# Expert tiles with stationary weights loaded by DMA, and a last feed-forward whose first tiles stand inside the attention ahead of it

**Trace summary.** The page is one execution under the profiler, slowest core; times in us unless marked ns, Lnnn a source line. Parts: engine busy times, 40 slices in busy tenths (PEclk is TensorE's granted clock), DMA queues, the critical chain, the costliest instruction groups (busy, mean ns, idle before and its releaser), DMA issues.

```text
span 527.7 us, 9443 instructions
## 1 busy us (share of the span) xinstructions
PE 457.0 (87%) x3051; PEld 319.8 (61%) x3051; DVE 374.4 (71%) x1359; ACT 280.5 (53%) x890; POOL 214.2 (41%) x242
## 2 busy tenths in 40 slices
PE   3970589999988899998798989998999999799776
PEld 2420489899653476667555645776665665387745
DVE  3799988946567276784567868888564466888576
ACT  2698467630422576661334634664334556888353
POOL 4999996030122720000220363211656566423242
PEclk9665569999999999999969999999999999899999
DMA  7207000000438000000001140000134121100001
GB/s 262 80 1 311 2 2 2 2 1 1 159 111 356 1 2 1 2 1 2 1 0 34 42 119 0 1 2 1 41 108 124 38 81 37 40 2 0 2 0 41
DMA packets 16215, 26.56 MB, mean 50 GB/s; under 512 B 2148, under 2 KB 13604, under 8 KB 15623
## 3 DMA queue, kind: packets, MB, share of 16 engines
q1 hardware_dynamic: 14694, 22.93, 12.6%
q0 software_dynamic: 1472, 3.03, 1.7%
HBM read 21.14 MB, written 6.81 MB: 53 GB/s over the span
## 4 chain that ended last, share of the span: by engine, by line
PE 64%; DVE 13%; POOL 11%; ACT 5%; issue 4%; DMA 2%; SPq 0%; ACTq 0%; DVEq 0%; POOLq 0%
PE bank L1992 5%; PE bank L270 3%; PE bank L1055 3%; PE bank L2366 3%; PE bank L792 3%; PE bank L1101 3%; PE bank L1082 3%; PE bank L2009 3%; PE bank L2332 2%; PE bank L706 2%; PE bank L1725 2%; DVE arenaB L440 2%; PE bank L263 2%; PE bank L1698 2%; PE bank L874 1%
## 5 line engine op out<-in xcount | busy, mean ns | idle before, releaser
L270 PE MATMUL bank<-in_ctx 128*128 128x512 f32 (+2 forms) x130 | 43.1, 461 | 0.0
L219 POOL TENSOR_SCALAR rtmp<-mv 128x4 f32<-128x4 f32 x12 | 3.0, 253 | 96.3 <-DVE mv L198 77.7
L2095 POOL DMA_INDIRECT ys_scratch<-arenaB,home x30 | 28.9, 964 | 19.0 <-ACT arenaB L2054 17.6
L1992 PE MATMUL bank<-arenaA,in_dft 128*128 x60 | 30.6, 594 | 1.2 <-issue 1.2
L2409 ACT ACTIVATE arenaB<-bank,arenaB 128x77 f32<-128x77 f32 x88 | 27.2, 356 | 5.5 <-DVE arenaB L2446 5.5
L270 PEld LDWEIGHTS bank<-in_ctx 128*128 128x128 f32 x130 | 21.2, 195 | 14.6 <-issue 13.7
L1112 DVE TENSOR_REDUCE nmax<-bank 128x1 f32<-128x512 f32 x32 | 20.5, 684 | 13.2 <-PE bank L1055 13.2
L2215 DVE TENSOR_TENSOR in_ffn<-in_dft,bank 128x256 f32<-128x256 f32 x30 | 12.6, 420 | 22.4 <-ACT in_dft L2064 22.1
L440 DVE MATCH_REPLACE8 arenaB<-arenaB 128x77 f32<-128x77 f32 x128 | 26.8, 222 | 0.0
L2009 PEld LDWEIGHTS bank<-arenaA,in_dft 128*128 128x128 f32 x120 | 15.7, 190 | 13.8 <-issue 13.7
L1165 ACT ACTIVATE arenaB<-bank,nmax 128x512 f32<-128x512 f32 x32 | 21.7, 683 | 4.3 <-DVE nmax L1112 2.6
(11 more groups left out here) (511 smaller groups left out, 1374.3 us busy)
## 6 DMA issues: line engine op xcount, KB each, us to landing
arenaA<-in_moe_dram SPq DMA_DIRECT2D x1, 3840.0 KB, 11.7
in_dft<-in_dft_dram SPq DMA_DIRECT2D x1, 2048.0 KB, 7.6
in_dft<-in_head_dram SPq DMA_DIRECT2D x1, 2048.0 KB, 7.4
arenaA<-in_l_dram SPq DMA_DIRECT2D x1, 2048.0 KB, 16.0
xs_scratch<-in_spare_dram SPq DMA_DIRECT2D x2, 975.0 KB
arenaB<-xs_scratch SPq DMA_DIRECT2D x6, 260.0 KB, 3.4
vw_scratch<-in_dft SPq DMA_DIRECT2D x32, 38.5 KB
arenaB<-vw_scratch SPq DMA_DIRECT2D x2, 576.0 KB, 4.8
```

Of the source, the lines that this page charges most:

```text
L270: nc.tensor.matmul(bank[into][:, 0:width], ident, packed["ctx"][:, 0:width], start=True, stop=True)
L1992: nc.tensor.matmul(bank[i % 2][:], xsT[:, g % 2, (i - i0) * P:(i - i0 + 1) * P], V["moe"][:, bass.ds(off[i], 2 * HE)], start=True, stop=Tr ...
L2095: nc.gpsimd.indirect_dma_start(out=A[f"ys_scratch{b}"], out_offset=bass.IndirectOffsetOnAxis(ap=home[:, b, j:j + 1], axis=0), in_=ys[b][:, ...
```

**Old kernel.**

- time, median of 3 runs: 530.29 us (529.65 to 531.14)
- profiled execution: 529.56 us, span 527.7 us
- PE busy: 457.0 us, 87% of the span
- DVE busy: 374.4 us, 71%
- ACT busy: 280.5 us, 53%
- POOL busy: 214.2 us, 41%
- share of PE in the chain that ended last: 64%

**Reference program.**

```python
def _L2_ffn_ref(x, router_w, expert_bias, w1, w3, w2, sw1, sw3, sw2):
    # E, NSH, TOPK = 8, 2, 2; DIM, HID = 128, 256
    ...
    def _ffn(x, w1, w2, w3):
        return jax.nn.silu(x @ w1.T) * (x @ w3.T) @ w2.T
    ...
    logits = xf @ router_w.T + expert_bias
    rw, sel = jax.lax.top_k(logits, TOPK)
    rw = jax.nn.softmax(rw.astype(jnp.float32), axis=-1).astype(x.dtype)
    onehot = jax.nn.one_hot(sel, E, dtype=x.dtype)
    combine = jnp.einsum('tk,tke->te', rw, onehot)

    def body(acc, ew):
        e1, e3, e2, cw = ew
        acc = acc + cw[:, None] * _ffn(xf, e1, e2, e3)
        return (acc, None)
    ...
def _L3_xattn_ref(x, context, Wq, Wk, Wv, Wo, bo):
    # 16 heads of 64, Nk = 77
    ...
    sim = jnp.einsum('bhid,bhjd->bhij', q, k) * SCALE
    attn = jax.nn.softmax(sim, axis=-1)
    out = jnp.einsum('bhij,bhjd->bhid', attn, v)
    ...
def _L3_ffn_ref(x, W_fc, ln_w, ln_b, W_proj):
    ...
    h = jnp.einsum('btd,hd->bth', x, absmean(W_fc))
    h = jax.nn.gelu(h, approximate=False)
    h = layernorm(h, ln_w, ln_b)
    return jnp.einsum('bth,dh->btd', h, absmean(W_proj))
```

**Change tried.** The expert tiles: the up product now has the weights as the stationary operand, in four blocks of 128 columns, and xsT (128 columns) as the moving one, so that its result is already transposed. The transposes and the copy behind them are gone. The tile's 128 x 512 weights come from DRAM into one of four buffers, by a DMA of SyncE whose address comes from a register; the buffer of tile i is refilled once the up product of tile i-4 is done. Four PSUM banks take the up products, and they wait for the product four tiles back. The second batch's offsets are read into TensorE's registers one in each tile, no longer 15 at one place. In the end of the tiles, the first batch's rstd and normalise are placed earlier.

The last feed-forward: the first batch's normalise, its transpose, and the first two tiles' up product, gelu and statistics are placed inside the last two tiles of the attention, with other PSUM banks and other SBUF for its buffers.

```diff
@@ -1875,8 +1875,8 @@
         sil2 = [part(arenaB, 8576, S), part(xt_flat, 0, S), part(xt_flat, S, S)]
         xs = part(arenaB, 0, NT2, ROW)
         rows = [part(arenaB, (NT2 + 2 * TB * b) * ROW, 2, TB, ROW) for b in range(NB)]
-        xsT, hTs, sils = part(packed["dft"], 1664, 2, S), part(packed["dft"], 2688, 2, HE), part(packed["dft"], 3200, 3, HE)
-        hids = part(packed["ffn0"], 0, 2, HE)
+        xsT, sils = part(packed["dft"], 1664, 2, S), part(packed["dft"], 3200, 3, HE)
+        hids = part(packed["ffn0"], 0, 3, HE)
...
+        w_in = [loaded["ffn0"], loaded["l2"], (masks_loaded, 32), (bias_rows, 48 + 16 * NB)]
+        wtile = [part(tmp2[:].rearrange("p t d -> p (t d)"), 0, 2 * HE), part(tmp2[:].rearrange("p t d -> p (t d)"), 2 * HE, 2 * HE),
+                 part(packed["dft"], 0, 2 * HE), part(packed["dft"], 2 * HE, 2 * HE)]
...
@@ -1969,28 +1972,31 @@
                     ins.then_inc(down_mm, 1)
             return off
 
-        def pe_offsets(pe, b):
+        def pe_offsets(pe, b, j0=0, j1=TILES):
 
             pe.wait_ge(*past(woff_ready, b + 1))
-            return nc.values_load_multi_w_load_instructions(woff[0:1, b, 0:TILES], engines=(mybir.EngineType.PE,), min_val=0, max_val=(NE - 1) * WE,
+            return nc.values_load_multi_w_load_instructions(woff[0:1, b, j0:j1], engines=(mybir.EngineType.PE,), min_val=0, max_val=(NE - 1) * WE,
                                                             skip_runtime_bounds_check_because="WE times a count of at most NE - 1 comparisons that hold")[1]
 
         def pe_tiles(pe, off):
 
             for i in range(NT2 + 2):
-                if i == 2 * len(TILE_GROUPS):
-                    off.extend(pe_offsets(pe, 1))
+                if i < TILES:
+                    off.extend(pe_offsets(pe, 1, i, i + 1))
                 if i < NT2:
                     g = OF2[i]
                     i0 = GROUPS2[g][0]
                     if i == i0:
                         pe.wait_ge(*past(xsT_ready, g + 1))
-                    if i < 2:
+                    if i < 4:
                         pe.wait_ge(hid_ready, NSTEP)
                     else:
-                        pe.wait_ge(*past(tile_hid, i - 1))
-                    nc.tensor.matmul(bank[i % 2][:], xsT[:, g % 2, (i - i0) * P:(i - i0 + 1) * P], V["moe"][:, bass.ds(off[i], 2 * HE)],
-                                     start=True, stop=True).then_inc(tile_up[0], 1)
+                        pe.wait_ge(*past(tile_hid, i - 3))
+                    pe.wait_ge(*past(w_in[i % 4], 16 * (i // 4 + 1)))
+                    for c in range(4):
+                        ins = nc.tensor.matmul(bank[i % 4][:, c * P:(c + 1) * P], wtile[i % 4][:, c * P:(c + 1) * P],
+                                               xsT[:, g % 2, (i - i0) * P:(i - i0 + 1) * P], start=True, stop=True)
+                    ins.then_inc(tile_up[0], 1)
                     if i == i0 + 1 and g + 1 < NG2:
                         pe_turn_tiles(pe, g + 1)
                     if i == NT2 - 3:
@@ -2000,21 +2006,15 @@
                     pe_scores3(pe, 0, i - NT2)
                 t = i - 2
                 if t >= 0:
-                    pe.wait_ge(*past(tile_hT, t + 1))
+                    pe.wait_ge(*past(tile_hid, t + 1))
                     if t < 2:
                         pe.wait_ge(moe_added, len(SHARED) - 1 + t)
                     else:
                         pe.wait_ge(*past(ys_ready, t - 1))
                     for c in range(2):
-                        ins = nc.tensor.matmul(bank[4 + t % 2][:, 0:P], hTs[:, t % 2, c * P:(c + 1) * P],
+                        ins = nc.tensor.matmul(bank[4 + t % 2][:, 0:P], hids[:, t % 3, c * P:(c + 1) * P],
                                                V["moe"][:, 2 * HE + c * P:NE * WE][:, bass.ds(off[t], P)], start=(c == 0), stop=(c == 1))
                     ins.then_inc(tile_down[0], 1)
-                t = i - 1
-                if 0 <= t < NT2:
-                    pe.wait_ge(*past(tile_hid, t + 1))
-                    for c in range(2):
-                        ins = nc.tensor.transpose(bank[2 + t % 2][:, c * P:(c + 1) * P], hids[:, t % 2, c * P:(c + 1) * P], ident)
-                    ins.then_inc(tile_turned[0], 1)
 
         def act_rows(act, b):
 
...
+        def sync_weights(sp, i0, i1):
+
+            for i in range(i0, i1):
+                b, j = i // TILES, i % TILES
+                if j == 0:
+                    sp.wait_ge(*past(woff_ready, b + 1))
+                at = nc.values_load_multi_w_load_instructions(woff[0:1, b, j:j + 1], engines=(mybir.EngineType.SP,), min_val=0, max_val=(NE - 1) * WE,
+                                                              skip_runtime_bounds_check_because="WE times a count of at most NE - 1 comparisons that hold")[1][0]
+                if i >= 4:
+                    sp.wait_ge(*past(tile_up, i - 3))
+                sp.dma_start(wtile[i % 4], A["moe"][:, bass.ds(at, 2 * HE)]).then_inc(w_in[i % 4][0], 16)
...
         def sync_tiles(sp):
 
             sp.wait_ge(pv2_mm, NT)
-            for b in range(NB):
-                sp.wait_ge(scattered[b], 16 * 2 * TB)
-                if b:
-                    for g in range(len(TILE_GROUPS)):
-                        sp.wait_ge(*past(xs_in[g], 16))
-                for g, (i0, i1) in enumerate(TILE_GROUPS):
-                    sp.dma_start(xs[:, b * TILES + i0:b * TILES + i1, :], A[f"xs_scratch{b}"][i0 * P:i1 * P, :].rearrange("(j p) d -> p j d", p=P)
-                                 ).then_inc(xs_in[g][0], 16)
-            for b in range(NB):
-                sp.wait_ge(ys_out[b], 16 * TILES)
-                for k in range(2):
-                    sp.dma_start(back[b][:, k * TB:(k + 1) * TB, :], A[f"ys_scratch{b}"][k * S:(k + 1) * S, :].rearrange("(q p) d -> p q d", p=P)
-                                 ).then_inc(back_in[b][0], 16)
+            sp.wait_ge(bias_rows, 48 + 16 * NB)
+            sync_weights(sp, 0, 4)
+            sync_rows_in(sp, 0)
+            sync_weights(sp, 4, 10)
+            sync_rows_in(sp, 1)
+            sync_weights(sp, 10, 24)
+            sync_back(sp, 0)
+            sync_weights(sp, 24, NT2)
+            sync_back(sp, 1)
 
@@ -2207,23 +2232,16 @@
 
         def vec_tiles(dve, st):
             Vv = nc.vector
-            for i in range(NT2 + 1):
-                if i < NT2:
-                    dve.wait_ge(*past(tile_silu, i + 1))
-                    if i >= 2:
-                        dve.wait_ge(*past(tile_turned, i - 1))
-                    Vv.tensor_tensor(hids[:, i % 2, :], sils[:, i % 3, :], bank[i % 2][:, HE:2 * HE], ALU.mult).then_inc(tile_hid[0], 1)
-                t = i - 1
-                if t >= 0:
-                    dve.wait_ge(*past(tile_turned, t + 1))
-                    if t >= 2:
-                        dve.wait_ge(*past(tile_down, t - 1))
-                    Vv.tensor_copy(hTs[:, t % 2, :], bank[2 + t % 2][:, 0:HE]).then_inc(tile_hT[0], 1)
+            for i in range(NT2):
+                dve.wait_ge(*past(tile_silu, i + 1))
+                if i >= 3:
+                    dve.wait_ge(*past(tile_down, i - 2))
+                Vv.tensor_tensor(hids[:, i % 3, :], sils[:, i % 3, :], bank[i % 4][:, HE:2 * HE], ALU.mult).then_inc(tile_hid[0], 1)
                 if i in (NT2 - 9, NT2 - 8):
                     vec_back(dve, st, 0, i - (NT2 - 9))
                 if i == NT2 - 7:
                     vec_moments(st, X, [0])
-                if i == NT2 - 4:
+                if i == NT2 - 5:
                     vec_normalise(dve, 9, X, xn, [0])
@@ -2388,12 +2405,15 @@
                 scores(n)
                 turn(n - 2)
                 product(n - 3)
+            pe.wait_ge(s3_exp, 3 * (NT - 1) + 1)
+            pe_turn(pe, ln_done, NT * 10, xn, [0], TURN4)
             turn(6)
+            pe.wait_ge(s3_exp, 3 * NT)
+            pe_hidden(pe, 0)
             product(5)
-            pe.wait_ge(s3_exp, 3 * NT)
             turn(7)
+            pe_hidden(pe, 1)
             product(6)
-            pe_turn(pe, ln_done, NT * 10, xn, [0])
             product(7)
 
         LASTW = HK3 - (CK3 - 1) * P
@@ -2431,8 +2451,12 @@
             for n in range(4, NT):
                 exps(n)
                 turned(n - 2)
+            act_turned(act, 8, which=[0], banks=TURN4)
+            nc.scalar.activation(warm[:], ident[0:1, 0:1], ACT.Gelu)
             turned(6)
+            act_gelu(act, 0)
             turned(7)
+            act_gelu(act, 1)
 
         def vec_attend3(dve, st):
             Vv = nc.vector
@@ -2486,31 +2510,41 @@
             turned(2)
             vec_norm3(dve, st, 3)
             added(1)
-            for n in range(5, NT):
+            moments(0)
+            moments(1)
+            for n in range(5, NT - 1):
                 shifts(n)
                 turned(n - 2)
                 vec_norm3(dve, st, n - 1)
                 added(n - 3)
-            dve.wait_ge(x3_added, TB)
-            vec_moments(st, X, [0])
```

(155 more changed lines are left out.)

**Estimate beforehand.** TensorE was taken to set the pace in the expert tiles, 1.54 us for each of 30; 530.3 - 11 + 1 - 3.5 was given as 515.8 us, rounded up to 517 us, range 510 to 525.

**After the run.** Run time went down by 1.1%.

The changed kernel takes 524.4 us (median, 522.26 to 525.47) against 529.97 us: a ratio of 0.989, 95% interval 0.987 to 0.992, so 5.6 us less. The forecast was 13 us less (517 us against 530.3).

The account below looks back on a forecast made before the run.

Parts of the forecast that it names:

- the 11 forecast: TensorE in the expert tiles: 6.3 us of transposes removed, about 1.5 and 3 us from two holes, together 11 us saved.
- 1 us was counted: Expert tiles' weight supply: 1 us taken off the gain for weights that land late.
- new waits: Whole kernel: the summed 515.8 us was rounded up to 517 for small new waits.
- The up product is no dearer with stationary weights: Expert tiles: 8 instructions of 128 moving columns take about 0.9 us, against 0.88 us before.
- The weights just make it: Expert tiles: a buffer is free about 4.5 us; 260 KB land in 3.4 us, so 256 KB should just make it.
- The slow case of the forecast: Weight transfers collide with scatters, each buffer cycle takes 7 us, 2.0 us per tile: 536 us; chance of slower 0.04.
- The two holes of the kernel before: TensorE waits at 401.33-403.30 and 433.25-437.70 us: about 1.5 of 2.0 and 3 of 4.5 us come back.
- the 15 offsets: TensorE idle 401.33-403.30 us while offsets are read in one place; reading one per tile returns perhaps 1.5 of 2.0 us.
- The end, 3.5 us: Last feed-forward's pipeline fill, 500.27-504.48 us: moving two tiles into attention's waits saves nearly 4.2, counted 3.5 for longer attention tiles.

**Why the prediction was right in sign and wrong in size.**

**The main cause.** The change gave 5.6 us, under half of the 13 forecast, because TensorE's shorter tiles were mostly lost to late weights: without the weight transfers the tiles take 45.1 us, with them 51.9, and 55.2 before the change. The gain at TensorE is there (10.1 us of the 11 forecast), but the supply takes 6.8 us of it where 1 us was counted. The sum itself has a slip that changes little: 530.3 - 11 + 1 - 3.5 is 516.8 and not 515.8, so the 517 leaves 0.2 us and not 1.2 for new waits.

**The up product is no dearer with stationary weights: right.** Eight instructions of 128 moving columns took 0.89 us, two of 512 had taken 0.86 to 0.88. The transposes, 0.21 to 0.22 us per tile, went.

**The weights just make it: the step that failed.** The forecast set the 4.5 us for which a buffer is free against a landing time of 3.4 us, the median of 260 KB row loads in the kernel before, and looked neither at the queue nor at what else would be moving. In most tiles that was right: median landing 3.6 us, no wait. But SyncE issues in order. For tile 10 of the 30 (counted from 0), from buffer free (400.04) to landed (408.22) it took 8.2 us: 0.96 until the second batch's scatters have landed, 2.76 until the four row loads have been issued and the weights' turn comes, 4.46 to land. TensorE stood for 3.5 us and then ran two tiles partly at 1.2 GHz, 1.9 us more. A smaller hole, 0.9 us, came before tile 24 at the first batch's gather; there the queue held the weights 0.7 us and the landing took 5.0.

Order and bytes both count. Moving only the row loads two tiles back in the queue made the tiles 3.3 us shorter and the kernel 521.0 us; halving the bytes without moving them made the tiles 4.2 us shorter, with 2.5 us of idle time left at tile 10 and none at tile 24; both together 4.6 us, with 1.8 us left before tile 12. What share of the landing time behind the rows is the rows' own transfer, and whether issuing them from another engine would free the weights, was not tried. The slow case of the forecast, 7 us for every cycle of a buffer, did not come: of the late tiles one took 8.2 us and the other 5.7.

The Trainium skill bears on this, in "DMA: Bandwidth & Descriptors", section "Queues, rings and completion order": on each DMA engine the descriptors of one issuing engine's row of rings are consumed in ring order. The traces fit this, though they do not show the rings: behind the rows weights of half the size took 3.9 us to landing in one place (whole ones 4.5) and 4.7 us from issue to the product's start in another (whole ones 4.8), and 2.1 us to landing by the median over all tiles.

**The two holes of the kernel before: over-read.** The forecast took the 4.5 us from 433.25 to 437.70 in the chain of waits as time in which TensorE waits for a batch's transposes (L263), to be cut by 3. The chain had left TensorE there and run through ScalarE, GpSimd and VectorE; beside it TensorE was still working. Its own timeline in the kernel before (L1992 up product, L2009 down product, L2016 transposes):

```profile
433.29 1.02 PE L1992 MATMUL bank<-arenaA,in_dft 128*128 x2
434.15 0.64 PE L2009 MATMUL bank<-arenaA,in_dft 128*128 x4
434.62 0.38 PE L2016 MATMUL bank<-in_ctx,in_ffn 128*128 128x128 f32 x2
434.84 1.02 PE L1992 MATMUL bank<-arenaA,in_dft 128*128 x2
436.72 1.31 PE L263 MATMUL bank<-in_ctx,xn 128*128 128x128 f32 x4 [0.86 <-DVE xn L233]
```

Idle 0.86 us and some 0.7 us of slow transposes (1.31 us against 0.60) were to be had, about 1.6 and not 3. At the 15 offsets the idle time was 1.24 us, not 2.0. With the 6.3 to 6.6 us of the transposes that makes about 9.3. Most of the rest up to 10.1 us is in the down products: every third or so had taken 0.53 us, and all take 0.45 now.

**What follows the tiles takes some back: not counted.** From the last product to the next transposes went 12.31 us before, 13.21 after, 13.05 without weight transfers. The end waits for GpSimd's last scatter. Its scatters, 1.26 us from start to start when back to back, were waiting for tiles before; after the change they are the slower of the two in the last tiles. The last one starts 1.8 us after the last product has ended, where it was 0.7 before (kernel after; the last product ends at 442.64):

```profile
440.67 0.95 POOL L2095 DMA_INDIRECT ys_scratch<-arenaB,home  x1 [0.30 <-issue]
441.93 0.96 POOL L2095 DMA_INDIRECT ys_scratch<-arenaB,home  x1 [0.30 <-issue]
443.19 0.95 POOL L2095 DMA_INDIRECT ys_scratch<-arenaB,home  x1 [0.30 <-ACT arenaB L2054]
444.45 0.96 POOL L2095 DMA_INDIRECT ys_scratch<-arenaB,home  x1 [0.30 <-issue]
```

**The end, 3.5 us: right.** From the transposes before the last attention to the end it is 70.58 us before and 66.85 after, 3.7 us less. The end part alone made the kernel 525.6 us, 4.4 less. The profiled executions differ in clock at the start of this stretch (0.71 of full speed before, 0.61 after, 1.00 with the end part alone), which goes with 1.3 us between the last two traces (66.85 and 65.58 us); so 3.7 is an estimate good to about 1 us. The pipeline's fill did move into the attention: two up products stand there now, and the first transposes of the feed-forward follow its last product at 498.52, where 504.48 was before.

**What to carry to other kernels.**

When a prefetch shares an in-order queue with transfers that wait for something, reckon from the moment the buffer is free to the landing, through all that stands in front of it in that queue: the wait, the issues, the bytes ahead. A landing time taken from another kernel's profile is only the last part, and it holds only for the traffic that it was measured in: here 3.4 us by the median before, up to 5.0 beside rows and gathers. And before a hole in the chain of waits is counted as an engine's idle time, look at that engine's own timeline.

**What the runs showed of the hardware.**

TensorE's granted clock fell behind idle stretches of 3.5 and 3.8 us (0.60 of full speed over the next 4.3 us in the first), and stayed at 1.00 behind those of 2.5, 1.8 and 1.7 us. At the start of the last attention it does not follow the idle time so simply: with the same code ahead and idle times of 2.48 and 2.42 us it was 0.71 over 4 us in the kernel before and 1.00 with the end part alone; behind 3.39 us it was 0.61 in the changed kernel, behind 3.21 us 1.00 without weight transfers, behind 3.23 us 0.50 with half the bytes and the rows later. What decides there stayed open.

Transfers of SyncE: 256 KB of weights landed in 2.7 to 5.0 us in the changed kernel, 128 KB in 2.1 us by the median. Four row loads in a row took 2.0 to 2.8 us to issue. GpSimd's scatters of 128 rows, back to back, took 1.26 us from start to start.
